# AdaLN block: modulation as columns and DMA-spread rows instead of matmul-spread rows

**Profiler page.** How to read it: one execution, slowest core, us unless ns; L and a number is a source line. 1 busy time by engine, 2 the same in 40 slices (tenths; PEclk the granted TensorE clock), 3 DMA queues, 4 the chain that set the end, 5 groups by cost and what they waited for, 6 DMA issues and landing times.

```text
span 732.4 us, 34164 instructions
## 1 busy us (share of the span) xinstructions
PE 677.2 (92%) x10144; PEld 592.0 (81%) x10144; DVE 601.3 (82%) x2346; ACT 508.4 (69%) x1380; POOL 403.9 (55%) x745
## 2 busy tenths in 40 slices
PE   3999999999999999999999999999994399999992
PEld 1388888888888888888888888888883399999992
DVE  7747888898888888888898888889876488888882
ACT  1268777777877877787777878777861277777771
POOL 2223555565455545555555555455543167777894
PEclk9999999999999999999999999999997599999997
DMA  3223445444454545444333434343431645555440
GB/s 77 68 48 91 129 113 139 120 132 115 134 130 109 140 113 137 113 129 115 99 102 109 118 98 110 108 107 98 109 80 46 191 116 142 138 145 136 134 126 14
DMA packets 118838, 81.99 MB, mean 112 GB/s; under 512 B 15887, under 2 KB 113441, under 8 KB 118800
## 3 DMA queue, kind: packets, MB, share of 16 engines
q1 hardware_dynamic: 111840, 63.20, 35.4%
q0 software_dynamic: 6528, 17.72, 6.6%
q10 hardware_dynamic: 432, 0.61, 0.3%
HBM read 49.87 MB, written 32.15 MB: 112 GB/s over the span
## 4 chain that ended last, share of the span: by engine, by line
PE 78%; DVE 9%; issue 7%; DMA 2%; ACT 1%; POOL 1%; SPq 1%; DVEq 1%; POOLq 0%; ACTq 0%
PE ring L1002 9%; PE ring L1010 9%; PE ring L1161 9%; PE o_ps L1027 7%; PE f_ps L967 5%; PE f_ps L1127 5%; PE o_ps L1171 4%; PE ring L1099 4%; PE f_ps L1171 4%; PE o_ps L1020 4%; DVE scoresT L666 3%; PE m_ps L1034 3%; PE m_ps L967 3%; PE m_ps L1109 2%; PE m_ps L1036 2%
## 5 line engine op out<-in xcount | busy, mean ns | idle before, releaser
L666 DVE TENSOR_TENSOR scoresT<-ring,causal 128x512 f32<-128x512 f32 x256 | 158.5, 680 | 2.4 <-PE ring L1002 2.4
L1002 PE MATMUL ring<-qfT,kfT 64*128 64x128 f32 x2048 | 133.3, 281 | 0.0
L1002 PEld LDWEIGHTS ring<-qfT,kfT 64*128 64x128 f32 x2048 | 120.9, 190 | 10.7 <-issue 10.7
L473 POOL TENSOR_TENSOR h_tmp<-xn,mod_bc 128x128 f32<-128x128 f32 x64 | 28.9, 452 | 158.1 <-DVE xn L791 128.2
L1010 PE MATMUL ring<-stack,proj_st 96*128 96x128 bf16 x1024 | 97.0, 222 | 4.4 <-DVE scoresT L666 0.4
L1010 PEld LDWEIGHTS ring<-stack,proj_st 96*128 96x128 bf16 x1024 | 67.3, 100 | 24.4 <-DVE scoresT L666 18.5
L533 ACT ACTIVATE qfT<-ring 128x512 f32<-128x512 f32 x128 | 75.8, 594 | 13.5 <-PE ring L1010 13.4
L496 POOL DMA_INDIRECT out_x<-spare,res_i x72 | 72.1, 1002 | 22.6 <-issue 19.5
L1027 PE MATMUL o_ps<-scoresT,vaug 128*32 128x128 f32 x2048 | 80.2, 273 | 0.0
L430 POOL DMA_INDIRECT dispatch<-stage,slot_i x64 | 65.8, 1027 | 24.4 <-issue 20.0
L540 ACT ACTIVATE kfT<-ring 128x512 f32<-128x512 f32 x128 | 70.0, 608 | 1.1 <-PE ring L1010 0.9
(11 more groups left out here) (200 smaller groups left out, 1799.0 us busy)
## 6 DMA issues: line engine op xcount, KB each, us to landing
parts_dram<-parts SPq DMA_DIRECT2D x192, 64.0 KB
stack<-parts_dram SPq DMA_DIRECT2D x64, 192.0 KB, 3.0
stack<-parts_dram SPq DMA_DIRECT2D x64, 128.0 KB, 3.1
xt<-dispatch SPq DMA_DIRECT2D x36, 200.0 KB, 2.5
qfT<-dispatch SPq DMA_DIRECT2D x36, 200.0 KB, 2.5
x_in<-in_L_attn_x SPq DMA_DIRECT2D x64, 64.0 KB, 2.4
stack<-parts_dram SPq DMA_DIRECT2D x64, 64.0 KB, 3.2
w_sb<-in_L_ffn_w SPq DMA_DIRECT2D x16, 256.0 KB, 3.1
```

The costliest lines, as they stand in the source:

```text
L666: v.tensor_tensor(scoresT[:, 4 * k:4 * k + 4, :], ring[:, (base + k) % 4, :].rearrange("p (j t) -> p j t", j=4), causal[:, None, :].to_bro ...
L1002: last = mm(ring[:, (base + 2 * G + h) % 4, P * (j % 4):P * (j % 4) + P], kfT[rows, j, :], qfT[u % 2][rows, j, :], start=True, stop=True, ...
```

**Starting point.**

| | before |
|---|---|
| median of 3 runs | 732.21 us |
| profiled execution, its own time | 734.24 us |
| span in the profile | 732.4 us |
| TensorE matmul busy | 677.2 us (92%) |
| VectorE busy | 601.3 us (82%) |
| ScalarE busy | 508.4 us (69%) |
| GpSimd busy | 403.9 us (55%) |
| TensorE's share of the chain that ended last | 78% |

**Computes.**

```python
mod = (silu(c) @ wmod).reshape(8, 6, 1, -1)          # c 8x128, wmod 128x768
sa, ca, ga, sb, cb, gb = (mod[:, k] for k in range(6))
ga = (2 * (ga >= 0) - 1) * maximum(abs(ga), 0.25)    # gb likewise
h = layernorm(x) * (1 + ca) + sa                     # x 8x1024x128
x = x + ga * attn(h)       # causal linear attention, 16 heads of 8, 64 relu features,
                           # then @ out_w + out_b
h = layernorm(x) * (1 + cb) + sb
x = x + gb * ffn(h)        # top-1 of 8 experts, 128 -> 512 -> 128, relu
```

**Modification.** The transposed c goes through silu, and two matmuls give saT and caT directly as columns. The other four rows come from one matmul behind the q, k, v of the first tile; they are clamped, stored to DRAM twice (two groups per batch entry), and read back spread over partitions: all gates in one load, shifts and second scales once per group. VectorE makes all wo_g in one operation, GpSimd makes ob_g one batch entry at a time. The loads at the start are issued in another order, two from ScalarE's queue, and the projection's stack is loaded half by SyncE and half by ScalarE. Memsets and constants of VectorE's setup move behind its step -1; the load of tile 4 moves behind the third stack.

```diff
 # SyncE
-            load(c_sb[:, :], c, "mod_in")
-            load(wmod_sb[:, :], wmod, "mod_in")
             load_x(0)
+            load(wqkv_sb[:, :], qkv_w, "qkv_in")
             load(proj_nat[:, 0, :], proj.rearrange("h d m -> (h d) m"), "proj_in")
...
+            def store_mods():
+                sp.wait_ge(s["dve_setup"], SETUP_ROWS)
+                for k in range(2):
+                    sp.dma_start(mod_dram.rearrange("(b k) f -> k b f", k=2)[k],
+                                 mod_rows[:, :, :].rearrange("p k e -> p (k e)")).then_inc(s["mod_out"], 16)
+            def load_gates():
+                sp.wait_ge(s["mod_out"], 32)
+                load(gates_bc, mod_dram.rearrange("(b k) f -> k b f", k=2)[0][:, 0:E][None, :, :].to_broadcast([P, BATCH, E]), "gates_in")
+            def load_shifts(g):
+                load(mod_bc[:, bass.ds(g, 1), :, :].rearrange("p g k e -> p g (k e)"),
+                     mod_dram[bass.ds(g, 1), E:4 * E][None, :, :].to_broadcast([P, 1, 3 * E]), "shifts_in")
...
+                if u == 2 and exists(-2) and exists(2):
+                    load_shifts(gr + 1)
...
+            parts_away(-2, -1, 2)
+            load_projs(range(0, 3))
+            stack_back(-2, -1, 2)
+            parts_away(-1, -1, 3)
+            store_mods()
+            stack_back(-1, -1, 3)
+            load_gates()
+            load_shifts(0)
+            parts_away(0, 0, 0)
+            stack_back(0, 0, 0)
+            next_x(0, 0)
 # GpSimd
+                if isinstance(n, int) and n == 0:
+                    pool.wait_ge(s["gates_in"], 16)
+                    pool.wait_ge(s["weights_in"], 16 * N_W)
+                    output_bias(0)
+                    pool.wait_ge(s["ob_steps"], 1)
+                    residual(0)
+                    residual(1)
+                    pool.wait_ge(s["dve_setup"], SETUP_DONE)
...
+                if isinstance(n, int) and 0 < n < BATCH:
+                    output_bias(n)
 # ScalarE
-            act.wait_ge(s["mod_in"], 16 * 2)
-            a.activation(c_tmp[:, 0, :], c_sb[:, :], ACT.Exp, scale=-1.0).then_inc(s["act_setup"], 1)
+            act.dma_start(c_sb[:, :], c).then_inc(s["c_in"], 16)
+            act.dma_start(wmod_sb[:, :], wmod).then_inc(s["mod_in"], 16)
+            act.wait_ge(s["pe_setup"], 1)
+            a.activation(c_tmp[:, 0, :], m_ps[:, 0:BATCH], ACT.Exp, scale=-1.0).then_inc(s["act_setup"], 1)
...
+                if isinstance(n, int) and n == -2:
+                    act.wait_ge(s["proj_out"], 16)
+                    for k in range(3, len(SLOT_W)):
+                        act.dma_start(proj_st[k * ROWS2:(k + 1) * ROWS2, :, :],
+                                      proj_dram[SLOT_W[k]].rearrange("j r c -> r j c")).then_inc(s["proj_stacked"], 16)
 # VectorE
-                if isinstance(n, int) and FIRST < n < 0:
-                    spread(n)
...
+                if isinstance(n, int) and n == 0:
+                    dve.wait_ge(s["gates_in"], 16)
+                    v.tensor_tensor(by_batch(wo_g), gates_bc[:, :, None, :].to_broadcast([P, BATCH, 2, E]),
+                                    wo_sb[:, None, None, :].to_broadcast([P, BATCH, 2, E]), ALU.mult).then_inc(s["wo_done"], 1)
 # TensorE
             pe.wait_ge(s["dve_setup"], SETUP_CT)
+            pe.wait_ge(s["mod_in"], 16)
             for k in range(2):
-                mm(ring[0:BATCH, k, 0:384], cT[:, :], wmod_sb[:, 384 * k:384 * k + 384], start=True, stop=True).then_inc(s["pe_setup"], 1)
...
+                last = mm(m_ps[:, 16 + 8 * k:24 + 8 * k], wmod_sb[:, k * E:(k + 1) * E], cT[:, :], start=True, stop=True)
+            def gate_rows():
+                mm(ring[0:BATCH, 0, 0:4 * E], cT[:, :], wmod_sb[:, 2 * E:6 * E], start=True, stop=True).then_inc(s["pe_setup"], 1)
+                pe.wait_ge(s["weights_in"], 16 * N_W)
+                tp(o_ps[:, 0:EXPERTS], gw_nat[:, :], EXPERTS).then_inc(s["pe_setup"], 1)
...
-                if isinstance(n, int) and FIRST < n < 0:
-                    spread(n)
+                if isinstance(n, int) and n == -2:
+                    gate_rows()
...
                 if isinstance(n, int) and n == -1:
                     pe.wait_ge(s["proj_stacked"], 16 * len(SLOT_W))
+                    pe.wait_ge(s["dve_setup"], SETUP_ROWS)
                 if isinstance(n, int) and n == 0:
-                    pe.wait_ge(s["spread_done"], 3 * BATCH)
+                    pe.wait_ge(s["dve_setup"], SETUP_DONE)
+                    pe.wait_ge(s["pool_consts"], POOL_CONSTS)
```

More of the change, by code:

```diff
@@ L70, in adaln_block @@
         proj_dram = nc.dram_tensor("proj_dram", [PARTS, PAIRS, ROWS2, P], BF16).ap()
+        mod_dram = nc.dram_tensor("mod_dram", [GROUPS, 4 * E], F32).ap()
         dispatch = nc.dram_tensor("dispatch", [EXPERTS * REGION, RW], F32).ap()
@@ L77, in adaln_block @@
         ones = sb("ones", [P, P], BF16)
-        batch_sel = sb("batch_sel", [BATCH, BATCH, P])
         iota_i = sb("iota_i", [P, 256], I32)
@@ L109, in adaln_block @@
         c_sb = sb("c_sb", [BATCH, E])
-        c_tmp = sb("c_tmp", [BATCH, 3, E])
+        c_tmp = sb("c_tmp", [P, 3, BATCH])
         cT = sb("cT", [P, BATCH])
-        mod_rows = sb("mod_rows", [BATCH, 6, E])
+        mod_rows = sb("mod_rows", [BATCH, 4, E])
         mod_bc = sb("mod_bc", [P, GROUPS, 3, E])
@@ L134, in adaln_block @@
         wmod_sb = kf[1][:, 0:6 * E]
-        mod_raw = kf[0][0:BATCH, 0:6 * E].rearrange("p (k e) -> p k e", k=6)
+        gates_bc = spare[:, 0:BATCH * E].rearrange("p (b e) -> p b e", b=BATCH)
         mod_tmp = scoresT[0:BATCH, 0:6, :].rearrange("p (a b) e -> p a b e", a=3)
@@ L182, in adaln_block @@
         s = {n: sem(n) for n in (
-            "waited", "mod_in", "weights_in", "proj_in", "proj_out", "proj_stacked", "spread_ready", "spread_done", "split_hi", "split_r", "split_mid", "split_lo", "parts_out", "stack0", "stack1", "ffn_weights_in", "pool_consts", "dve_setup", "pe_setup", "act_setup", "pool_setup",
+            "waited", "c_in", "mod_in", "qkv_in", "weights_in", "proj_in", "proj_out", "proj_stacked", "mod_out", "gates_in", "shifts_in", "wo_done", "ob_steps", "split_hi", "split_r", "split_mid", "split_lo", "parts_out", "stack0", "stack1", "ffn_weights_in", "pool_consts", "dve_setup", "pe_setup", "act_setup", "pool_setup",
             "x_in0", "x_in1", "x_in2", "x_in3", "ln1_steps", "std1_done", "xT_ready", "hT_done", "qkv_ready",
@@ L196, in adaln_block @@
         stored = [s[f"out{k}"] for k in range(FUNROLL)]
-        IDENT_KNOWN, HEADS_KNOWN, POOL_CONSTS = 8, 10, 19
-        N_W = 9
+        IDENT_KNOWN, HEADS_KNOWN, POOL_CONSTS = 7, 9, 17
+        N_QKV, N_W = 4, 5
         N_FFN_LOADS = 4 * EXPERTS
-        SETUP_SILU, SETUP_CT, SETUP_PROJ, SETUP_ROWS, SETUP_MOD, SETUP_DONE = 11, 12, 20, 32, 35, 56
-        SPREAD = {-3: (0,), -2: (1, 2), -1: (3, 4, 5, 6, 7)}
+        SETUP_CT, SETUP_MOD, SETUP_PROJ, SETUP_ROWS, SETUP_GATE, SETUP_DONE = 11, 13, 21, 29, 30, 51
         PAD_I_KNOWN, PADS_KNOWN, ROWS_KNOWN, TABLES_DONE = 1, 2, 21, 25
@@ L237, in y_ps, with by_batch @@
             return o_ps[:, 0:E] if k == 0 else f_ps[:, 0, 0:E]
-        def spread_ps(b):
-            return (o_ps[:, :], f_ps[:, 0, :])[b % 2]
         def hid_ps(k, q):
             return ring[:, 2 * k + q // 2, (q % 2) * P:(q % 2 + 1) * P]
+        def by_batch(t):
+            return t[:, :, :].rearrange("p (b k) e -> p b k e", k=2)
         def turn2(n, gr, u):
@@ L269, in load_x @@
                 sp.dma_start(x_in[t][:, :], x_t[t * P:(t + 1) * P, :]).then_inc(x_loaded[t], 16)
-            load(c_sb[:, :], c, "mod_in")
-            load(wmod_sb[:, :], wmod, "mod_in")
             load_x(0)
+            load(wqkv_sb[:, :], qkv_w, "qkv_in")
             load(proj_nat[:, 0, :], proj.rearrange("h d m -> (h d) m"), "proj_in")
-            load(wqkv_sb[:, :], qkv_w, "weights_in")
-            load(gw_nat[:, :], gate_w, "weights_in")
[L277 to L281, removed]
+            with nc.allow_non_contiguous_dma(reason="bias columns"):
+                load(qb_col[:, :], qkv_b[0:E][:, None], "qkv_in")
+                load(kb_col[:, :], qkv_b[E:2 * E][:, None], "qkv_in")
+            load(vb_row[:, :], qkv_b[2 * E:3 * E][None, :].to_broadcast([P, E]), "qkv_in")
+            load_x(1)
+            load(gw_nat[:, :], gate_w, "weights_in")
+            load_x(2)
             load(wo_sb[:, :], out_w, "weights_in")
@@ L285, in _, with load_projs @@
             load(eb_row[:, :], expert_bias[None, :].to_broadcast([P, EXPERTS]), "weights_in")
-            load_x(2)
-            load_x(3)
             sp.wait_ge(s["dve_setup"], SETUP_PROJ)
             sp.dma_start(proj_dram.rearrange("k j r c -> (j r) k c"), proj_parts[:, :, :]).then_inc(s["proj_out"], 16)
-            sp.wait_ge(s["proj_out"], 16)
-            for k, part in enumerate(SLOT_W):
-                load(proj_st[k * ROWS2:(k + 1) * ROWS2, :, :], proj_dram[part].rearrange("j r c -> r j c"), "proj_stacked")
+            load_x(3)
```

(138 more changed lines are left out.)

**After the run.** The kernel now needs 1.6% less time.

| | before | after |
|---|---|---|
| median | 733.41 us (4 runs) | 722.43 us (4 runs, 721.27 to 724.62) |
| ratio to before | | 0.9844, 95% interval 0.9821 to 0.9867 |
| profiled execution, its own time | 734.24 us | 721.27 us |
| span in the profile | 732.4 us | 719.4 us |

The kernel is faster by 1.56%, 11.4 us of 733.4; the ratio is taken over the runs, and the two medians lie 11.0 us apart. The profiled execution after is the lowest of the four, so its span difference of 13.0 us is somewhat more than the change is worth.

What follows compares the result with a forecast made beforehand. Only the prologue was taken to change, its features bound by the stack instead of the spreads: 16.2 us earlier, less about 0.7 us given back, takes 15.5 off 732.2, giving 716.7 us, range 712.5 to 721.5 us.

Steps and rivals of the forecast that it cites:

- gain ahead of the first features: Prologue: with the spreads off TensorE, the first features start at 18.8 us instead of 35.04, 16.2 us earlier.
- the new bound of the prologue: Prologue: first q, k, v at 7.6 us, then the unchanged road to the stack, 11.2 us, so features at 18.8 us.
- 7.6 us: Prologue: estimated time of the first q, k, v matmul, waiting for x, weights and the short column chain; before, 17.48 us.
- 11.2 us: Prologue: time from the first q, k, v to the stack's landing, as before, 28.7 minus 17.48 us.
- I give back about 0.7 us: Behind the prologue: VectorE's multiplication of gated weights, the fourth tile's late load and later shift loads cost 0.7 us together.
- A premise of it: Prologue: gates, store, broadcast load and projection loads fit into the 11.2 us between first q, k, v and features.
- The way to slower: TensorE's cold clock: an idler prologue delays its rise by three tiles, each some 7 us longer; near 737 us; slower 0.03.

**Why the prediction was partly right: the gain was as forecast, the loss behind it too small.**

The kernel got faster, as forecast, but by 11 us and not by 15.5; 722.43 us lies just above the range of 712.5 to 721.5 us. The gain ahead of the first features came as forecast; the step that failed is the price of what comes behind them: it was put at 0.7 us and was 4.4 us.

**Main cause of the outcome.** TensorE's first features no longer stand behind eight spread matmuls of about 1.9 us each, and start at 19.19 us instead of 35.05 us. With the spreads put back on TensorE and the rest of the change at the start kept, above all the early columns, the features started at 29.63 us and the kernel took 728.06 us. So of the 15.9 us at that point, 5.4 us are the early columns' and 10.4 us the spreads'. About 4.4 us is lost again further on, 3.2 us of it in one step, because the load of 512 KB of gates that replaced the spreads makes tile 4's x late. By the last tile's q, k, v the changed kernel is 11.6 us ahead, close to the 11.0 us between the medians.

**Right: the new bound of the prologue.** The forecast had the first q, k, v at 7.6 us, the stack 11.2 us behind it, and the features at 18.8 us. They came at 7.71 and 19.19 us, 11.5 us apart, and TensorE's wait ahead of them, 5.80 us, is put down to the stack's DMA. The features came 15.9 us earlier than before, against 16.2 us forecast. The 11.2 us were read from the trace before. The 7.6 us were an estimate, and that it came out within 0.1 us is partly luck: it hung on the load of wmod, the modulation's weights, which landed 1.2 us later than before (at 5.6 us, against 4.4 us), and TensorE waited 2.88 us for them.

**Wrong: the term "I give back about 0.7 us".** It put together VectorE's one multiplication of all gated output weights, the late load of the fourth tile (tile 4), and the shifts' loads. It should have been about 4.4 us (16.07 us won by tile 3, 11.64 us left at tile 63):

- A premise of it failed. The forecast had gates, store and broadcast load fit into the 11.2 us between the first q, k, v and the features, so from 7.6 to 18.8 us. The rows of gates and shifts were made by 14.3 us, but their stores stood in SyncE's queue behind the second tile's parts and went out at 18.2 us; the gates' load stood behind its stack, went out at 21.5 us and landed at 30.7 us, beside the stores of tile 2's parts.
- Tile 4's late load alone cost 3.2 us. The prediction saw the load move behind the third stack and priced it as a small delay in a queue. It did not follow what that place waits for. The third stack waits for its parts' stores, which are under way beside the gates: the gates took 9.2 us from issue to landing, and the parts' last store 3.53 us, where that of the first tile took 2.18 us. That store landed at 31.75 us, the stack's issues ended at 33.16 us, and tile 4's load followed at 33.34 us, when VectorE was to need x 1.4 us later. The load has a second condition, that tile 0's residual has been taken from its slot, which now needs the gates; that was met by 32.18 us, so here it was not the last to end.
- VectorE's wait of 1.50 us for that x held back the masks of the scores and let TensorE idle for 1.79 us. After that the granted clock fell to 0.50 for the stretch from 39 to 41 us, and the step took 11.07 us where 7.90 us is usual. The wait and the half-speed stretch behind it are both in the 3.2 us.
- With tile 4's x loaded at 9.76 us, everything else as changed, that step took 7.98 us and the kernel 718.99 us, 0.9802 of before. With the gates of one batch entry alone (64 KB, landed in 3.4 us; the other entries' left out) and the order of the loads kept, the step took 8.58 us and the kernel 718.5 us. The interval of the second ratio (0.9783 to 0.984) overlaps that of the changed kernel (0.9821 to 0.9867), so there the step's trace says more than the time. Both times lie in the forecast range, some 2 us above the 716.7 us named.
- VectorE's multiplication, 2.51 us long in the kernel with tile 4's x loaded early, cost TensorE next to nothing: it fits where VectorE waited 2.11 us in the kernel before.

```profile
50.06 0.17 DVE L678 TENSOR_SCALAR den<-o_ps 128x16 f32<-128x16 f32 x1 [2.11 <-PE o_ps L967]
```

**Not seen: 1.3 us between tiles 6 and 14.** These steps overlap with the loads of expert weights, and one step stands out with 8.98 us, in which TensorE waited 0.6 us for a stack. From tile 6 to 13 the changed kernel lost 1.1 us against the kernel before, and that with tile 4's x loaded early 1.2 us; that with one entry's gates lost 0.2 us, though it loads the same shifts, and that with the spreads back on TensorE, which loads no shifts, 0.2 us too. So the shifts' loads don't explain it by themselves. The two kernels that lost more are those with the wide gates, but these had landed at 30.7 us, long before tile 6 at 59.74 us. With one profile each the cause stays open.

**The way to slower did not come.** The forecast's rival was a clock that rises three tiles later because TensorE idles in the prologue, for a time near 737 us. The scores of tile 0 took 3.79 us in both kernels, and those of tile 1 2.06 us after against 1.99 us before: the rise came in the same tile.

The Trainium skill's page "TensorE: Matmul & The Clock Gate", Part 1, says that half rate is the default and that activity releases it. The trace agrees: 0.50 after the idle from 36.0 to 37.7 us, and 1.00 in the same stretch where nothing idled (tile 4's x early).

**What to carry to other kernels.**

Work that leaves the critical engine for a DMA comes back as a landing time. Ask when that DMA can go out behind what its queue already holds, which stores and loads run beside it until it lands, and which later load goes out only after those, rather than pricing the place in the queue alone. Freeing a buffer by a copy can take a load out of that chain: one 0.28 us copy on GpSimd, with the load moved ahead of the gates, took 3.1 us off a step here. Sending the first batch entry's gates by themselves and the rest behind them suggests itself, but was not tried. And a wait on TensorE can cost more than its length if the clock falls behind it: here 1.79 us of idle went with 3.2 us of loss.

**What was not expected of the hardware.**

The gates' load, 1,024 pieces of 512 bytes read from the same few rows of DRAM, took 9.2 us from issue to landing (8.6 us in the kernel with tile 4's x loaded early), or about 57 GB/s (524,288 bytes over 9.2 us). It did not run alone: the shifts' 192 KB, also read from one row for all partitions, went out 0.5 us behind it. A stack's 192 KB, also in pieces of 512 bytes but from different rows, landed in a median of 3.1 us. Between 26 and 30 us the DMA engines' busy share was 0.92 at 108 GB/s, with the stores of parts among it. That reading the same rows over and over is what makes it slow was not tried by itself.

The Trainium skill's page "DMA: Bandwidth & Descriptors", section "Anatomy of one DMA", gives a fit, for transfers issued by GpSimd, of 2.0 us plus bytes over 436 GB/s. For 512 KB that would be an estimate of 3.2 us; the measured 9.2 us on SyncE's queue is nearly three times as long, and the measurement decides here.

VectorE's multiplication of all gated output weights took 2.53 us from 31.80 us in the changed kernel. Of GpSimd's three residuals at that time, the second started while it ran, at 32.14 us, and took 2.50 us, where the first and the third took 0.46 and 0.45 us. The load of tile 5 waited 0.9 us for it; TensorE did not. It is one place in one profile, and what joins the two was not tried.

```profile
31.72 3.34 POOL L476 TENSOR_TENSOR xg<-x_in,ob_g 128x128 f32<-128x128 f32 x3 [0.20 <-POOL ob_g L481]
```

The granted clock in the table by stretches doesn't always tell of a slow TensorE. In the kernel before it reads 1.00 from 41 to 45 us, though the scores there took 3.79 us; in the changed kernel it reads 0.50 from 20 to 28 us for scores of the same 3.79 us. The durations of equal instructions are the better witness.

```profile
41.00:45.00 4.00, 4.00 (x38) 3.78 (x37) 2.08 (x4) 1.02 (x4) 2.15 (x4) 1.00 0.14 35
```

```profile
20.00:28.00 8.00, 7.08 (x55) 6.36 (x55) 1.37 (x3) 4.64 (x11) 1.55 (x3) 0.50 0.68 93
```

The first of these two rows is of the kernel before, the second of the changed one.
